# Expert stages fed by transposing DMAs, a final stage without GpSimd, and a scatter straight from SBUF

## The chip, the cores and the metric

The kernel runs on one core of a Trainium2 chip. The metric is the device time of one execution in microseconds (us). The engines are TensorE (PE; its weight loads are PEld), VectorE (DVE), ScalarE (ACT), GpSimd (POOL) and SyncE (SP, which here only issues DMAs). DMAs are issued by SP and by POOL. Line numbers (L1118) are those of the kernel before, unless a text says otherwise.

## The reference

The input x is 16 x 512 rows of 128 numbers, 8192 tokens in all. Two layers follow each other, and each computes `x = x + s * silu(f)` from the layer norm `xn` of x.

```python
xn = layernorm(x)
s = L0_attn(xn, Wq, Wk, Wv)                  # softmax attention, one head, 512 keys
g = silu(L0_ffn(xn, gate_w, gate_b, w1, b1, w2, b2))
x = x + s * g
xn = layernorm(x)
s = L1_attn(xn, W_qkv)                       # linear attention, 16 heads
g = silu(L1_ffn(xn, router_W, router_b, W1, b1, W2, b2))
x = x + s * g
```

Both `ffn` are mixtures of eight experts of which each token uses one: `y = act(xn @ w1[e] + b1[e]) @ w2[e] + b2[e]`, with 512 hidden units. In layer 0 the activation is gelu, and e is the larger index of the two best experts; in layer 1 it is relu, and y is weighted with the probability of the best expert. The output is x after layer 1.

## The kernel before, in words

Each layer has three stages, written out by hand as one program per engine, with semaphores between them. The norm stage normalises units of 1024 tokens, splits them into a high and a low float16 half (`xn16`) and finds each token's expert. The attention stage works on 512 tokens at a time; beside it POOL sorts the tokens by expert: it scatters their rows (high half, low half, token number: 258 float16) with indirect DMAs into a table `sorted_rows` in DRAM, in which every expert begins at a multiple of 256 rows. The expert stage goes through that table in MT = 39 tiles of 256 rows.

In a step of the expert stage before, SP loads a tile into `xg` (ring of 4). TensorE transposes its four 128 x 128 blocks into PSUM (`turn`, L1362), VectorE copies them to `xgt` (L1104), TensorE multiplies them with `w1` (`up`, 12 matmuls of 256 columns, L1175 to L1177 with `xgt`), ScalarE applies the activation (four L702) and makes one high half (L709), VectorE makes the other high half and the low halves (L1114, L1116, L1118), TensorE multiplies with `w2` (`down`, 24 matmuls of 128 columns, L1175 to L1177 with `h`), VectorE adds the bias into `y_sb` (two buffers, L1123) and copies the 256 token numbers to `ids` (L1129), and POOL scatters the two halves of `y_sb` by these numbers to `experts_y` in DRAM (two L511). In program order step s has turn(s), up(s-1), down(s-2) on TensorE and the copy of s, the hidden layer of s-1 and the sum of s-2 on VectorE. The bias add of a tile waits until the scatter of the tile two earlier has landed, since it writes that tile's `y_sb`.

Which expert's weights a tile takes is known only at run time. Each engine that needs it reads a stretch of `tile_expert` into registers (`experts_of`, a TENSOR_LOAD at L269): TensorE, VectorE and ScalarE run eight steps, then a loop of eight steps a turn, then the rest, and read the registers at each of these joints.

After the second expert stage comes the final stage: SP loads the 8 units of `experts_y` back, ScalarE takes silu with the gate as scale (L736; for units 1 and 3 VectorE multiplies by the gate first, L1158, and ScalarE takes one silu of the whole unit, L731), VectorE multiplies with s (L782), and the sum with x is made by POOL for the even units (L456) and by VectorE for the odd ones (L786). SP stores unit by unit.

The rows to be sorted are not scattered from `xn16` itself: for every 512 tokens POOL copies positions, rows and token numbers into staging buffers (L493, L494, L496) and waits for the copies before it issues four indirect DMAs (L500).

Of the kernel before, what the change touches and what calls it, by code (L numbers as in the profile page):

```python
# [41 lines left out]
def build(nc, x_d, wq_d, wk_d, wv_d, gate_w, gate_b, ew1, eb1, ew2, eb2, wqkv_d, router_w, router_b,  # L42
# [20 lines left out]
    ROW = 2 * D + 2  # L63
    MTP = MT + 1
# [8 lines left out]
    with ExitStack() as ctx:  # L73
# [3 lines left out]
        def sem(name):  # L77
# [4 lines left out]
        xn16 = sb("xn16", [P, NT, 2, D], F16)  # L82
# [11 lines left out]
        pool_carrier = sb("pool_carrier", [P, 3], F32)  # L94
# [9 lines left out]

        xg = sb("xg", [P, 4, 2, ROW], F16)
        wsmall = xg[:, :, :, :].rearrange("p s t n -> p (s t n)").bitcast(F32)[:, 0:6 * D].rearrange(
# [27 lines left out]
        pos_io = sb("pos_io", [P, 2, K], U32)  # L134
        row_io = w_in[:, :, :, :].rearrange("p a b n -> p a (b n)").bitcast(U32)[:, :, 0:K * ROW // 2].rearrange(
            "p a (k n) -> p a k n", k=K)
        token = sb("token", [P, NT], U32)
        ids = sb("ids", [P, 4, 2], U32)
# [21 lines left out]
        xgt = sb("xgt", [P, 2, 2, TS], F16)  # L160
# [12 lines left out]
        LOADS = [(0,), (1, 2), (3, 4), tuple(range(5, NU))]  # L173

        GATED = (1, 3)
# [28 lines left out]
                 "staged", "scat00", "scat01", "scat02", "scat03", "scat10", "scat11", "scat12", "scat13",  # L204
                 "ld0", "ld1", "ld2", "ld3", "xg_t", "xg_s", "up", "h", "h_hi", "h_hi_v", "h_lo", "down", "y_v",
                 "ids", "st0", "st1", "st2", "st3"]
# [7 lines left out]
        FIN = {n: sem(f"fin_{n}") for n in ["y_in0", "y_in1", "y_in2", "y_in3", "gated", "silu", "times_att", "added0", "added1"]}  # L214
# [31 lines left out]
        def unit_att(l, u):  # L246

            return unit_slots(1 - l, u).rearrange("p o (k d) -> p (o k) d", k=K)

# [28 lines left out]
        def _(sp_):  # L278
# [53 lines left out]
            def experts(l):  # L332
                def rows(t, s):

                    part = t[bass.ds(s * TS, TS)] if not isinstance(s, int) else t[s * TS:s * TS + TS]
                    return part.rearrange("(t p) n -> p t n", p=P)

                def step(s, j, r):

                    past(sp_, L[l]["xg_t"], s - 3)  # L340
                    past(sp_, L[l]["ids"], s - 3)
                    src = rows_d[l][bass.ds(s * TS, TS)] if not isinstance(s, int) else rows_d[l][s * TS:s * TS + TS]
                    sp_.dma_start(xg[:, r, :, :], src.rearrange("(t p) n -> p t n", p=P)).then_inc(
                        L[l][f"ld{r}"], 16)
                for p in range(2):
                    for k in range(K):
                        sp_.wait_ge(L[l][f"scat{p}{k}"], 16 * NB // 2)
                for s in range(4):
                    step(s, 0, s)
                with sp_.Fori(1, MT // 4) as j:  # L350
                    for r in range(4):
                        step(4 * j + r, j, r)
                for s in range(MT // 4 * 4, MT):
                    step(s, s // 4, s % 4)

                for r in range(4):
                    sp_.wait_ge(L[l][f"st{r}"], 32 * len(range(r, MT, 4)))
# [27 lines left out]
            def store(u):  # L385
                sp_.wait_ge(FIN[f"added{u % 2}"], u // 2 + 1)
                sp_.dma_start(unit_rows(out_d, u), unit(x_sb, u)).then_inc(s_out[u % 2], 16)
# [3 lines left out]
            for u in range(NU):  # L391
                store(u)
            for p in range(2):
                sp_.wait_ge(s_out[p], 16 * NU // 2)
# [3 lines left out]
        def _(pool):  # L398
            g = nc.gpsimd
            g.memset(pool_carrier[:], 0.0)  # L400
# [32 lines left out]

            def carry(i):

                return g.tensor_tensor(pool_carrier[:, i:i + 1], pool_carrier[:, 0:1], pool_carrier[:, 0:1], ALU.add)
# [21 lines left out]
            def norm_stage(l):  # L458
                S = L[l]

                def body(j):
# [5 lines left out]
                    for p in range(2):  # L467
                        u = 2 * j + p
                        pool.wait_ge(S["hi"], u + 1)
                        hl = unit(xn16, u)  # L470
                        g.tensor_tensor(hl[:, :, 1, :], xnf[:, p, :, :], hl[:, :, 0, :], ALU.subtract).then_inc(  # L471
                            S["lo"], 1)
# [7 lines left out]
            def scatter(l):  # L480

                pool.wait_ge(L[l]["routed"], 3)
                pool.wait_ge(s_zeroed[l], 16)

                for part in ("w1_lo", "w2_lo"):
                    pool.wait_ge(L[l][part], E)

                def body(b, j, p):

                    for k in range(K):  # L490
                        past(pool, L[l][f"scat{p}{k}"], 16 * j)
                    st = L[l]["staged"]
                    g.tensor_copy(pos_io[:, p, :], tiles(pos, b)).then_inc(st, 1)  # L493
                    g.tensor_copy(row_io[:, p, :, 0:D], tiles(xn16, b).rearrange("p k h d -> p k (h d)").bitcast(U32)  # L494
                                  ).then_inc(st, 1)
                    g.tensor_copy(row_io[:, p, :, D:D + 1], tiles(token, b).unsqueeze(2)).then_inc(st, 1)  # L496
                    pool.wait_ge(st, 3 * b + 3)
                    carry(1)
# [941 lines left out]
```

## Time and profile before

| | us |
|---|---|
| median of 3 runs | 770.19 |
| lowest and highest | 768.21, 770.66 |
| profiled execution, its own time | 765.88 |
| its span in the trace | 764.1 |
| first expert stage, from TensorE's first transposes to the landing of the last scatter | 234.2 to 371.1 |
| second expert stage, the same | 586.5 to 724.9 |
| final stage, from there to the end of the span | 724.9 to 764.1 |

The page lists for the span: PE busy 509.0, DVE 602.0, ACT 499.6, POOL 438.4 us. No engine is busy throughout; the share of an engine over the whole span says little here, since each stage has another order of engines. The two expert stages take 275 of the 764 us. In a row of the timeline the columns are start, duration, engine, line, operation, output <- input, and in brackets the idle time before it with what ended it. A matmul's duration includes its passage through the array: the pace of matmuls is read from their starts.

### The profile page before, as it was taken

Reading aid. Unit: us, or ns where it says so; the run is one execution under the profiler, and the core shown is the slowest. Engines: PE = TensorE matmul, PEld = TensorE weight load, DVE = VectorE, ACT = ScalarE, POOL = GpSimd, SP = SyncE. Lnnn points to the kernel's source line nnn. Section 1 sums busy time; section 2 is a strip of 40 time slices with the busy share of each in tenths; the row PEclk is TensorE's granted clock in tenths of the full one; section 3 lists DMA queues with packets and bytes.
Section 4 is the critical chain, followed back from the end, with each engine's and each line's share of the span. In section 5 each row is a group of like instructions: output and inputs, shape, how many; then the busy total and the mean of one; then the engine's idle time right before and its main releaser. Section 6 shows DMA issues by size and latency. Waiting matters only on the chain.

```text
span 764.1 us, 19695 instructions
## 1 busy us (share of the span) xinstructions
PE 509.0 (67%) x5739; PEld 424.4 (56%) x5740; DVE 602.0 (79%) x1482; ACT 499.6 (65%) x1127; POOL 438.4 (57%) x490
## 2 busy tenths in 40 slices
PE   1134569999998889899002334577766898899500
PEld 0134257777787889888002231455545897898500
DVE  7999797888786778677399978788887876787466
ACT  3465258888886667567256665689887666676353
POOL 2666038888501676567336642787881665766633
PEclk9975599999999999999655555899999999999955
DMA  9318901111201232222343110111111222322195
GB/s 241 112 57 340 303 23 44 45 43 43 62 1 33 74 88 73 68 70 67 100 121 111 55 57 0 39 46 42 42 42 42 70 70 70 84 76 67 35 274 165
DMA packets 77750, 64.84 MB, mean 85 GB/s; under 512 B 7962, under 2 KB 69728, under 8 KB 77696
## 3 DMA queue, kind: packets, MB, share of 16 engines
q1 hardware_dynamic: 68608, 47.27, 21.8%
q0 software_dynamic: 9088, 16.88, 6.8%
q8 instruction: 30, 0.49, 0.3%
q14 instruction: 24, 0.20, 0.1%
HBM read 32.77 MB, written 33.18 MB: 86 GB/s over the span
## 4 chain that ended last, share of the span: by engine, by line
PE 44%; DVE 32%; issue 8%; ACT 7%; DMA 4%; POOL 3%; DVEq 0%; SPq 0%; ACTq 0%; POOLq 0%
PE bank L1176 13%; PE bank L1175 12%; PE bank L1177 12%; PE bank L1262 3%; DVE x_sb L786 3%; POOL experts_y L511 3%; DVE stats L800 3%; PE bank L1362 2%; DVE ss L1028 2%; DMA experts_y<-prob,ids 2%; DVE w L263 2%; DVE nw_a L838 1%; DVE work L782 1%; ACT tv L543 1%; DVE mv L830 1%
## 5 line engine op out<-in xcount | busy, mean ns | idle before, releaser
L511 POOL DMA_INDIRECT experts_y<-prob,ids x156 | 174.4, 1118 | 138.4 <-DVE prob L1123 96.3
L702 ACT ACTIVATE pt<-bank,b 128x256 f32<-128x256 f32 x312 | 122.8, 474 | 81.5 <-PE bank L1177 57.9
L500 POOL DMA_INDIRECT sorted_rows<-w_in,pos_io x128 | 125.2, 978 | 34.4 <-issue 33.8
L1175 PE MATMUL bank<-w,h 128*128 x624 | 116.4, 220 | 4.7 <-DVE h L1118 4.7
L1176 PE MATMUL bank<-w,h 128*128 x624 | 115.6, 220 | 0.0
L1177 PE MATMUL bank<-w,h 128*128 x624 | 115.4, 220 | 0.0
L1175 PE MATMUL bank<-xgt,w 128*128 128x256 f16 x312 | 86.7, 278 | 2.1 <-DVE xgt L1104 2.1
L1177 PE MATMUL bank<-xgt,w 128*128 128x256 f16 x312 | 86.9, 278 | 0.0
L1176 PE MATMUL bank<-xgt,w 128*128 128x256 f16 x312 | 86.8, 278 | 0.0
L543 ACT ACTIVATE tv<-x_sb,shift,nw_y 128x128 f32<-128x128 f32 x112 | 44.0, 480 | 57.5 <-DVE shift L842 57.5
L1118 DVE TENSOR_TENSOR h<-pt,h 128x512 f16<-128x512 f32 x78 | 54.0, 693 | 18.5 <-ACT h L709 18.3
L1175 PEld LDWEIGHTS bank<-w,h 128*128 128x128 f16 x624 | 61.2, 98 | 7.9 <-issue 5.7
L471 POOL TENSOR_TENSOR xn<-tv,xn 128x1024 f16<-128x1024 f32 x16 | 36.9, 2308 | 48.5 <-DVE xn L816 48.5
L1176 PEld LDWEIGHTS bank<-w,h 128*128 128x128 f16 x624 | 61.1, 98 | 4.5 <-issue 0.3
L1175 PE MATMUL bank<-rw,slots 128*128 128x8 f16 x128 | 11.7, 170 | 75.6 <-ACT slots L549 69.3
L1177 PEld LDWEIGHTS bank<-w,h 128*128 128x128 f16 x624 | 61.2, 98 | 0.0
L1200 PE MATMUL bank<-ident,xn 128*128 128x128 f16 x256 | 29.1, 311 | 46.2 <-POOL xn L471 46.2
L1116 DVE TENSOR_TENSOR h<-pt,h 128x512 f16<-128x512 f32 x78 | 54.2, 695 | 2.7
L1175 PEld LDWEIGHTS bank<-rw,slots 128*128 128x128 f16 x128 | 10.5, 103 | 78.2 <-ACT slots L549 59.4
L990 DVE TENSOR_REDUCE nmax<-bank 128x1 f32<-128x512 f32 x64 | 44.1, 689 | 11.9 <-PE bank L1177 10.4
L1011 DVE TENSOR_TENSOR pt<-bank,pt 128x512 f16<-128x512 f32 x64 | 43.9, 686 | 11.9 <-ACT pt L625 9.9
L1200 PEld LDWEIGHTS bank<-ident,xn 128*128 128x128 f16 x256 | 26.2, 146 | 47.6 <-POOL xn L471 47.6
(221 smaller groups left out, 1752.4 us busy)
## 6 DMA issues: line engine op xcount, KB each, us to landing
sorted_rows<-h SPq DMA_DIRECT2D x2, 5031.0 KB, 25.6
xg<-sorted_rows SPq DMA_DIRECT2D x78, 129.0 KB, 2.2
h<-experts_y SPq DMA_DIRECT2D x10, 512.0 KB, 5.3
x_sb<-in_L_attn_x SPq DMA_DIRECT2D x8, 512.0 KB, 5.4
w_in<-in_L_ffn_w SPq DMA_DIRECT2D x16, 256.0 KB, 3.3
w_in<-in_L_ffn_W SPq DMA_DIRECT2D x16, 256.0 KB, 3.1
out<-x_sb SPq DMA_DIRECT2D x8, 512.0 KB, 4.0
experts_y<-prob,ids POOLq DMA_INDIRECT x156
```

Of the source, the lines that this page charges most:

```text
L500: g.indirect_dma_start(rows_d[l][:, :], bass.IndirectOffsetOnAxis(pos_io[:, p, k:k + 1], 0), row_io[:, p, k, :].bitcast(F16), None).then_i ...
L511: g.indirect_dma_start(y_d[l][:, :], bass.IndirectOffsetOnAxis(ids[:, s % 4, t:t + 1], 0), y_sb[:, s % 2, t, :], None, bounds_check=NT * P ...
L543: a.activation(xnf[:, p, k, :], x[:, k, :], ACT.Identity, scale=nw_y[:, n:n + 1], bias=shift[:, n:n + 1]).then_inc(S["xn"], 1)
L702: a.activation(h32[:, g, c * TS:c * TS + TS], bank[:, 2 + 2 * (r % 2) + g, c * TS:c * TS + TS], ACT.Gelu if l == 0 else ACT.Relu, bias=b1[ ...
L990: v.tensor_reduce(nmax[:, q:q + 1], bank[:, q, :], AX.X, ALU.max, negate=True).then_inc(S["rmax"], 1)
L1011: v.tensor_tensor(pt16[:, q % 2, 1, :, :], bank[:, 4 + q % 2, :].rearrange("p (k n) -> p k n", k=K), pt16[:, q % 2, 0, :, :], ALU.subtract ...
L1116: v.tensor_tensor(lo[:, 0, :], h32[:, 0, :], hi[:, 0, :], ALU.subtract).then_inc(S["h_lo"], 1)
L1118: v.tensor_tensor(lo[:, 1, :], h32[:, 1, :], hi[:, 1, :], ALU.subtract).then_inc(S["h_lo"], 1)
L1175: pe.matmul(out, left(0), right(0), start=start, stop=False)
L1176: pe.matmul(out, left(0), right(1), start=False, stop=False)
L1177: return pe.matmul(out, left(1), right(0), start=False, stop=stop)
L1200: m = pe.transpose(dst[:, h, k, :], hl[:, i * K + k, h, :], ident16[:])
```

## The change

- Step of the expert stage: SP loads a tile with a transposing DMA (`dma_start_transpose`) into `xgt`, which is now a ring of 6, and with a second DMA the 256 token numbers, single 4-byte elements at a stride of 516 bytes, into `ids`. Both count on one semaphore `ld`. The transposes on TensorE, the copy to `xgt` and the copy to `ids` on VectorE are gone. Step s has up(s), down(s-1) on TensorE, the hidden layer of s and the sum of s-1 on VectorE.
- SP's DMAs are written out for all 39 steps. The transposing DMA of step s waits for up(s-6), the DMA of the numbers for the landed scatter of step s-6.
- TensorE and VectorE run 12 steps, a loop of 12 a turn (two turns), and 3 steps; they read 12 and 11, then 13 and 12, then 4 and 4 register values. ScalarE keeps its loop of 8.
- `xn16` has rows of 258 float16 with the token number in the last two; POOL scatters from it directly, 64 indirect DMAs a layer without staging copies.
- Final stage: six semaphores for the loads instead of four, unit 5 is gated by VectorE as well, the sums with x are all on VectorE, in half units, and SP stores half units.

```diff
-        xn16 = sb("xn16", [P, NT, 2, D], F16)
+        xn16 = sb("xn16", [P, NT, ROW], F16)
-        LOADS = [(0,), (1, 2), (3, 4), tuple(range(5, NU))]
-        GATED = (1, 3)
+        LOADS = [(0,), (1,), (2,), (3,), (4,), tuple(range(5, NU))]
+        GATED = (1, 3, 5)
 # SP, expert stage
-                    sp_.dma_start(xg[:, r, :, :], src.rearrange("(t p) n -> p t n", p=P)).then_inc(
-                        L[l][f"ld{r}"], 16)
+                def step(s):
+                    j, r = s // RING, s % RING
+                    src = rows_d[l][s * TS:s * TS + TS]
+                    past(sp_, L[l]["up"], 2 * (s - RING + 1))
+                    sp_.dma_start_transpose(xgt[:, r, :, :], src[:, 0:2 * D]).then_inc(L[l][f"ld{r}"], 16)
+                    past(sp_, L[l][f"st{r}"], 32 * j)
+                    sp_.dma_start(ids[:, r, :].unsqueeze(2),
+                                  src[:, 2 * D:ROW].bitcast(U32).rearrange("(t p) n -> p t n", p=P),
+                                  allow_slow_non_contiguous=True).then_inc(L[l][f"ld{r}"], 16)
 # POOL, scatter
-                    g.tensor_copy(pos_io[:, p, :], tiles(pos, b)).then_inc(st, 1)
...
-                    carry(1)
-                    for k in range(K):
-                        g.indirect_dma_start(rows_d[l][:, :], bass.IndirectOffsetOnAxis(pos_io[:, p, k:k + 1], 0),
-                                             row_io[:, p, k, :].bitcast(F16), None).then_inc(L[l][f"scat{p}{k}"], 16)
+                for t in range(NT):
+                    past(pool, L[l][f"scat{t % 4}"], 16 * (t // 4))
+                    g.indirect_dma_start(rows_d[l][:, :], bass.IndirectOffsetOnAxis(pos[:, t:t + 1], 0),
+                                         xn16[:, t, :], None).then_inc(L[l][f"scat{t % 4}"], 16)
 # VectorE, expert stage
+                def of_sum(u, j, r, e):
+                    dve.wait_ge(S["down"], u + 1)
+                    past(dve, S[f"st{(r - 2) % RING}"], 32 * (2 * j + (r - 2) // RING + 1))
+                    v.tensor_tensor(y_sb[:, r % 2, :, :],
...
                 def step(s, j, r, e):
                     if within(s, MT):
-                        dve.wait_ge(S["xg_t"], s + 1)
...
+                        hidden(s, r)
                     if within(s - 1, MT):
+                        of_sum(s - 1, j, r - 1, e)
 # VectorE, final stage
                 for u in range(NU):
+                    times_att(u)
                     if u + 1 in GATED:
...
-                    weigh(FIN, y_last[u], u, u % 2, 1)
+                    plus_x(u)
 # TensorE, expert stage
                     if within(s, MT):
-                        turn(s, j, r)
+                        up(s, j, r, e[at + 1])
                     if within(s - 1, MT):
-                        up(s - 1, r + 1, e[at + 1])
-                    if within(s - 2, MT):
-                        down(s - 2, r, e[at])
+                        down(s - 1, r - 1, e[at])
```

On VectorE, one step inside the expert loop of the kernel before (`pt` holds the hidden layer in float32, `prob` is `y_sb`, ISA and REGISTER_ALU rows compute wait values):

```order
L1102 REGISTER_ALU
L23 ISA
L1104 COPY xgt<-bank 128x512
L1113 ISA
L1114 CAST h<-pt 128x512
L1116 TENSOR_TENSOR h<-pt,h 128x512
L1118 TENSOR_TENSOR h<-pt,h 128x512
L1123 ISA
L1123 TENSOR_TENSOR prob<-bank,b 128x256
L1129 COPY ids<-xg 128x2
```

The same step after the change:

```order
L1085 ISA
L1086 CAST h<-pt 128x512
L1087 REGISTER_ALU
L1088 TENSOR_TENSOR h<-pt,h 128x512
L1090 TENSOR_TENSOR h<-pt,h 128x512
L1096 ISA
L1096 TENSOR_TENSOR prob<-bank,b 128x256
```

Six operations have become four; the cast, the two subtractions and the sum keep their order, and the sum is now directly followed by the next step's cast.

In the final stage of the kernel before, VectorE's rows for the first four units are these (POOL has the even units' sums):

```order
L1158 TENSOR_TENSOR h<-h,gate 128x1024
L782 TENSOR_TENSOR h<-h,slots 128x1024 x2
L786 TENSOR_TENSOR x_sb<-x_sb,h 128x1024
L1158 TENSOR_TENSOR tv<-tv,gate 128x1024
L782 TENSOR_TENSOR tv<-tv,slots 128x1024 x2
L786 TENSOR_TENSOR x_sb<-x_sb,tv 128x1024
```

and after the change:

```order
L1134 TENSOR_TENSOR h<-h,slots 128x512 x2
L1150 TENSOR_TENSOR h<-h,gate 128x1024
L1141 TENSOR_TENSOR x_sb<-x_sb,h 128x512 x2
L1134 TENSOR_TENSOR h<-h,slots 128x512 x2
L1141 TENSOR_TENSOR x_sb<-x_sb,h 128x512 x2
L1134 TENSOR_TENSOR tv<-tv,slots 128x512 x2
L1150 TENSOR_TENSOR tv<-tv,gate 128x1024
L1141 TENSOR_TENSOR x_sb<-x_sb,tv 128x512 x2
L1134 TENSOR_TENSOR tv<-tv,slots 128x512 x2
L1141 TENSOR_TENSOR x_sb<-x_sb,tv 128x512 x2
```

All sums with x stand on VectorE, in halves of 512 columns, and unit 0 is multiplied before unit 1 is gated.

## Rows read from the trace of the kernel before

**Rows 1.** The page's head line.

```profile
span 764.1 us, 19695 instructions
```

**Rows 2.** Stretches: window, length, busy PE, PEld, DVE, ACT, POOL, clock, DMA share, GB/s.

```profile
242.90:369.90 127.00, 112.89 (x1479) 103.24 (x1476) 94.83 (x221) 81.91 (x185) 87.01 (x78) 0.98 0.25 70
595.80:723.70 127.90, 114.05 (x1482) 104.74 (x1479) 94.69 (x221) 80.87 (x184) 87.36 (x78) 0.97 0.25 70
```

**Rows 3.** Timeline of TensorE, transposes of three steps in a row.

```profile
243.78 0.39 PE L1362 MATMUL bank<-ident,xg 128*128 128x128 f16 x4
246.88 0.39 PE L1362 MATMUL bank<-ident,xg 128*128 128x128 f16 x4
249.76 0.39 PE L1362 MATMUL bank<-ident,xg 128*128 128x128 f16 x4
```

**Rows 4.** Timeline of TensorE, one step and the joint behind it.

```profile
253.07 0.27 PE L1175 MATMUL bank<-xgt,w 128*128 128x256 f16 x1
...
254.38 0.22 PE L1175 MATMUL bank<-w,h 128*128 x1
...
255.66 0.22 PE L1177 MATMUL bank<-w,h 128*128 x1
257.78 0.39 PE L1362 MATMUL bank<-ident,xg 128*128 128x128 f16 x4 [1.90 <-issue]
```

**Rows 5.** Timeline of POOL in the first expert stage.

```profile
250.59 1.35 POOL L511 DMA_INDIRECT experts_y<-prob,ids  x1 [0.30 <-issue]
252.24 0.98 POOL L511 DMA_INDIRECT experts_y<-prob,ids  x1 [0.30 <-issue]
...
259.49 0.98 POOL L511 DMA_INDIRECT experts_y<-prob,ids  x1 [0.30 <-issue]
263.11 0.98 POOL L511 DMA_INDIRECT experts_y<-prob,ids  x1 [2.64 <-DVE prob L1123]
```

**Rows 6.** Timeline of VectorE over the same steps.

```profile
250.38 0.69 DVE L1118 TENSOR_TENSOR h<-pt,h 128x512 f16<-128x512 f32 x1 [0.23 <-ACT h L709]
250.99 0.42 DVE L1123 TENSOR_TENSOR prob<-bank,b 128x256 f32<-128x256 f32 x1
...
251.39 0.42 DVE L1104 COPY xgt<-bank 128x512 f16<-128x512 f16 x1
251.87 0.43 DVE L1114 CAST h<-pt 128x512 f16<-128x512 f32 x1
```

**Rows 7.** Line L269: operation, count, ns min/median/max, first and last start.

```profile
L269 PEldq TENSOR_LOAD <-tile_expert x10: 1076/2228/2306, 232.9 to 689.5; - x10
```

**Rows 8.** DMA issues: names, queue, count, KB each, median us to landing.

```profile
xg<-sorted_rows SPq DMA_DIRECT2D x78, 129.0 KB, 2.2
...
out<-x_sb SPq DMA_DIRECT2D x8, 512.0 KB, 4.0
...
rw<-in_L_ffn_gate_w SPq DMA_DIRECT2D x1, 4.0 KB, 3.4
```

**Rows 9.** Line L343: SP's time for issuing one tile's load.

```profile
L343 SPq DMA_DIRECT2D xg<-sorted_rows x78: 368/373/476, 205.7 to 705.8; - x78
```

**Rows 10.** Chain that ended last, a scatter from its issue to its landing.

```profile
722.76 2.12 DMA experts_y<-prob,ids
```

**Rows 11.** Groups by line: the staging copies, busy us, mean ns.

```profile
L494 POOL COPY w_in<-xn 128x512 uint32 (+1 forms) x32 | 19.6, 612 | 0.0
```

**Rows 12.** Timeline of VectorE in the final stage.

```profile
733.20 1.23 DVE L1158 TENSOR_TENSOR h<-h,gate 128x1024 f32<-128x1024 f32 x1 [12.50 <-DMA tv<-experts_y]
734.35 2.43 DVE L782 TENSOR_TENSOR h<-h,slots 128x1024 f32<-128x1024 f32 x2
...
754.69 3.25 DVE L786 TENSOR_TENSOR x_sb<-x_sb,w 128x1024 f32<-128x1024 f32 x1
```

**Rows 13.** Timeline of ScalarE in the final stage.

```profile
729.59 2.44 ACT L736 ACTIVATE h<-h,gate 128x128 f32<-128x128 f32 x8 [13.30 <-DMA h<-experts_y]
```

**Rows 14.** Timeline of POOL in the final stage.

```profile
753.60 3.25 POOL L456 TENSOR_TENSOR x_sb<-x_sb,w 128x1024 f32<-128x1024 f32 x1 [2.29 <-DVE w L782]
```

More of the change, by code:

```diff
@@ L63, in build @@
     ROW = 2 * D + 2
+    RING = 6
+    TURN = 2 * RING
     MTP = MT + 1
@@ L332, in experts @@
             def experts(l):
[L333 to L342, printed above, removed]
-                    sp_.dma_start(xg[:, r, :, :], src.rearrange("(t p) n -> p t n", p=P)).then_inc(
-                        L[l][f"ld{r}"], 16)
-                for p in range(2):
-                    for k in range(K):
[L347 to L357, printed above, removed]
+                def step(s):
[7 more added lines that the diff above has]
+                                  allow_slow_non_contiguous=True).then_inc(L[l][f"ld{r}"], 16)
+                for i in range(4):
+                    sp_.wait_ge(L[l][f"scat{i}"], 16 * NT // 4)
+                for s in range(MT):
+                    step(s)
+                for r in range(RING):
+                    sp_.wait_ge(L[l][f"st{r}"], 32 * len(range(r, MT, RING)))
             def load_y(l, u, slot, loaded):
@@ L518, in _ @@
                 experts(l)
-            for u in range(0, NU, 2):
-                add_up(FIN, u, y_last[u])
         @block.scalar
@@ L730, in final @@
                         act.wait_ge(FIN["gated"], GATED.index(u) + 1)
-                        a.activation(y, y, ACT.Silu).then_inc(FIN["silu"], 1)
-                        continue
-                    act.wait_ge(*y_in(u))
+                    else:
+                        act.wait_ge(*y_in(u))
                     gates = unit(gate, u)
-                    for k in range(KU):
-                        last = a.activation(y[:, k, :], y[:, k, :], ACT.Silu, scale=gates[:, k:k + 1])
-                    last.then_inc(FIN["silu"], 1)
+                    for h in range(2):
+                        part = slice(KH * 2 * h, KH * 2 * h + KH * 2)
+                        if u in GATED:
+                            a.activation(y[:, part], y[:, part], ACT.Silu).then_inc(FIN["silu"], 1)
+                            continue
+                        for k in range(part.start, part.stop):
+                            last = a.activation(y[:, k, :], y[:, k, :], ACT.Silu, scale=gates[:, k:k + 1])
+                        last.then_inc(FIN["silu"], 1)
             norm_stage(0)
@@ L1096, in experts, with hidden @@
                 S = L[l]
+                def hidden(u, r):
+                    hi, lo = (h16[:, r % 2, n, :, :].rearrange("p (g c) n -> p g (c n)", g=2) for n in range(2))
+                    past(dve, S["down"], u - 1)
+                    dve.wait_ge(S["h"], 4 * u + 2)
+                    v.tensor_copy(hi[:, 0, :], h32[:, 0, :]).then_inc(S["h_hi_v"], 1)
+                    dve.wait_ge(S["h_hi_v"], u + 1)
+                    v.tensor_tensor(lo[:, 0, :], h32[:, 0, :], hi[:, 0, :], ALU.subtract).then_inc(S["h_lo"], 1)
+                    dve.wait_ge(S["h_hi"], u + 1)
+                    v.tensor_tensor(lo[:, 1, :], h32[:, 1, :], hi[:, 1, :], ALU.subtract).then_inc(S["h_lo"], 1)
```

169 lines of the change are left out of this document (72 added, 97 removed).

## The prediction

> **What bounds the kernel now.** I read the page's head for the span [rows 1], then the table of stretches for the two expert stages, then the timelines of TensorE, POOL and VectorE inside one of them, and last the final stage. The head gives 764.1 us; the execution itself took 765.9. The stretches show that from POOL's first to its last scatter an expert stage takes 127 us at a clock of 0.97 to 0.98 of full speed, so at the level of 2.4 GHz. TensorE is busy for 113 of them, VectorE for 95, POOL for 87 and ScalarE for 82 [rows 2]. TensorE is nearest to its limit, yet a stage of 39 steps has 3.26 us a step, and the timeline shows two different parts in that.
>
> Inside a block of eight steps TensorE's transposes follow each other after 3.10 and 2.88 us, so 2.99 a step [rows 3]. A step's own matmuls start over 2.65 us: the 12 `up` take 254.38 - 253.07 = 1.31, the 24 `down` 255.66 - 254.38 = 1.28 and one interval more, 1.34. Four transposes at the interval of a `down` matmul, 0.056, add 0.22 [rows 4]. The sum is 2.87, what the shorter interval has; every other step loses 0.2 more.
>
> At the joint between blocks TensorE stands from its last matmul at 255.66 to 257.78, 2.1 us [rows 4], most of it the read of nine register values, whose median is 2.2 us [rows 7]. There are four such joints in a stage. POOL shows them too: it waits 2.64 us for VectorE's sum [rows 5].
>
> POOL has almost no room of its own. A scatter instruction takes 0.98 us and 0.30 pass to the next, so a pair needs 2 x 1.28 = 2.57. But the second of a pair takes 1.35 in the middle of a block [rows 5]. It started at 250.59 while L1118 was running until 251.07 [rows 6], and its surplus of 0.37 is the 0.48 that L1118 still had less 0.11. The scatter at 252.24 started while only the last 0.06 of a cast was left, and took 0.98; the one at 259.49 took 0.98 as well. I read this as: POOL must wait where one of VectorE's operations between two SBUF tiles is under way as it starts.
>
> **The step.** TensorE loses the transposes: 2.65 us remain, 2.65 to 2.85 with the loss of every other step. VectorE loses the copy of 0.42 and the small copy of the numbers; cast, two subtractions, sum remain, some 2.2 us [rows 6]. ScalarE is unchanged at 82 / 39 = 2.1. POOL loses nothing: 2.57 and its waits. So POOL takes over, and the wait must be worked out anew. It starts a pair 0.8 us after the sum has ended (251.41 to 252.24), so 1.2 after the sum's start, and its second instruction 2.5 to 2.57 after it. L1118 starts 0.61 before the next sum [rows 5, 6], which for a step of 2.8 us is 2.2 after this one, and it runs to 2.9. The second instruction then finds 0.3 to 0.4 of L1118 left and waits 0.2 to 0.3. That closes at a step of 2.57 + 0.23 = 2.80. The lower bound is TensorE's 2.65, the upper the present 2.99.
>
> Of the 39 steps about five at the ends are fill and drain, which change little. The block gains 34 x (2.99 - 2.80) = 6.4 us a stage, 12.9 in both.
>
> **The joints.** Four of 2.1 us become three: two with 13 register values, one with 4. Nine values cost 2.1; in proportion, 13 would cost 3.0, and with a fixed part not more than 2.1. I take 2.6, and 1.2 for the last: 6.4 instead of 8.4, 2.0 a stage and 4.0 in both. Bounds: 3.0 + 3.0 + 1.5 to 2.1 + 2.1 + 0.9, so 0.9 to 3.3 a stage. VectorE's reads stand behind the same step as TensorE's and lie under its wait, as now. ScalarE's joints at 8, 16 and 32 lose the cover of TensorE's; it has 0.7 us of room a step, and I cost them at nothing (bound: 1 us each, 6 in all).
>
> **The start of a stage** loses the first transposes and copy, 0.4 + 0.4 and a handover of 0.3 [rows 4, 6], and pays for reading 12 values instead of 7: in proportion to the joint's 2.1 for nine 1.2, with a fixed part down to nothing; I take 0.4. That is 0.7 a stage, 1.4 in both.
>
> **The loads.** They are what no row of before shows. A tile's load lands after 2.2 us and holds SP for 0.37 [rows 8, 9]. Now there are two DMAs a step, one that transposes and one of 256 single elements. The lower bound of their cost is nothing: they are issued when up(s-6) and the scatter of s-6 are done, over two steps, some 6 us, before TensorE needs them, and the second landing of 2.2 us fits. The upper bound is a queue that handles them one after the other, each at a landing time. Even a 4 KB load of 32-byte pieces took 3.4 us [rows 8], and a step that waited for one such landing would be 3.4 us long. I take nothing, since the nearest row, the same 128 KB, leaves 0.6 us even if loads did not overlap at all. SP waits for the scatter of s-6 with the next transposing DMA queued behind that wait; this costs the next step's load some of its lead and nobody else waits for SP.
>
> A second path goes through the landing. The sum of tile u waits for the scatter of u-2: 1.28 to its second instruction, 2.1 to the landing [rows 10], 0.42 for the sum, 0.8 to POOL, 4.6 us for two steps. At 2.3 a step it is hidden; it would set the pace of 2.8 if landings grew by 1.0 us.
>
> For the transposes the Trainium skill has two rules that pull apart. "VectorE: DVE Perf Modes", section "The three transpose paths", gives 1309 ns for a 128 x 128 block by DMA and 390 by TensorE; four blocks in a row would be an estimated 5.2 us a step and some 160 us lost. "Advanced Engine Details and Errata", section "X-Bar Transpose (TRN2)", says that transposing DMAs are as fast as others, by which the loads cost nothing. No trace here shows either.
>
> **The scatter of rows.** POOL saves its staging copies, of which the largest are 19.6 us in both layers [rows 11], and ends earlier. Attention hides it before and after. I cost it at nothing; a faster VectorE beside it could give up to 3 us.
>
> **The final stage.** VectorE now works from 733.20 to 754.69 + 3.25 = 757.94. Its sums take 3.25 us because POOL makes its own at the same time, also 3.25; its products take 1.21 [rows 12, 14]. Without POOL I price a half operation at 0.64, between half of 1.21 and the 0.69 of L1118 with the same 512 columns [rows 6, 12]: 32 x 0.64 + 3 gates of 1.22 = 24.1 us. It can start when ScalarE has finished the first half of unit 0, at 729.59 + 1.22 = 730.8 [rows 13]; with 0.6 of waiting for the second half it ends at 755.5, 2.4 earlier. The last store is half a unit; of the 4.0 us of a whole one [rows 8] I take 0.9 off (0 to 2). Sum 3.3, bounds 1.5 to 6.
>
> **Sum**: 12.9 + 4.0 + 1.4 + 3.3 = 21.6 us, so 744.3 for an execution like the profiled one. The median of the runs is 770.2, 4.3 above it; I forecast by the same difference and round to 748.
>
> **Rivals.**
> 1. The step keeps its 2.99 us. For it: POOL's wait shifts with VectorE's order, and after the change a first instruction may meet L1118 as well; longer landings would do the same by the second path. Against: the same wait would have to come out at the same size by chance. Gains 12.9 less: 761.
> 2. TensorE sets the step at 2.65: POOL's instructions fall between VectorE's operations and take 0.98 each, as at 259.49. Against: only 0.08 us of room. 34 x 0.15 x 2 = 10 more: 738.
> 3. The slower side: the loads set the step. SP's queue handles a transposing DMA and one of single elements one after the other, and a step needs as long as they do together. The first six tiles are loaded ahead, so 33 steps a stage pay. The gain of 21.6 is used up at 2.8 + 21.6 / 66 = 3.13 us a step; at the 3.4 of the small load the time is 748 + 66 x 0.6 = 788. For it: 256 elements of 4 bytes are as many pieces as the whole tile had before. Against: lead of six tiles, and the plain load of a tile needs 2.2. The skill's 1309 ns a block speaks for it, its other rule against.
> 4. The change does not do what it says at the joints: reading 13 values takes as much longer as there are more, and ScalarE's joints show. 4 less for the joints, 6 more for ScalarE: 758. This lies with rival 1.
>
> **Chances.** Forecast 0.44 (740 to 757), rivals 1 and 4 together 0.24 (757 to 767), rival 2 0.16 (731 to 740), rival 3 0.16 (770 to 800). A difference under 0.3%, 767.9 to 772.5, could not be told from no change. Faster: 0.44 + 0.16 and nearly all of rivals 1 and 4, 0.79. Same 0.06, from the edges of 1 and 3. Slower 0.15. The range for 8 in 10 is 732 to 770: it leaves out most of rival 3 and a rest of rival 2.
>
> **What would show it.** Step: no more gaps of 2.99 between the first `up` matmuls of neighbouring steps but 2.8, with POOL back to back (0.30 between instructions) and second instructions of 1.1 to 1.25 us. Joints: three pauses of TensorE, two of about 2.6. Loads: `up` never waits for a DMA to `xgt` or `ids`; if it does for over 0.3 us a step, rival 3 is right and the forecast wrong. Final stage: VectorE's half sums at 0.64, and its last operation some 31 us after the last scatter has landed. A step of 2.99 or more with unhurried loads would make the step's term wrong.

## The result, and the profile after

The changed kernel takes 745.6 us (median of four runs, 742.7 to 752.0) where the kernel before takes 769.2 beside it: a ratio of 0.971 [0.963, 0.978]. The forecast was 748. The total came out, but its terms did not. The four runs of the changed kernel spread over 9 us and the profiled one, 747.7 us, is among the slower, so the gain is 23.6 us by the medians and 18.1 us by the two traces. The profiled execution has this span, 18.1 us under [rows 1]:

```profile
span 746.0 us, 18280 instructions
```

Both traces are cut at the same events: the last matmul of softmax attention, the first `up` of an expert stage, the landing of its last scatter, and the start of the last eight matmuls of linear attention.

| stretch | before | after | change | forecast |
|---|---|---|---|---|
| start to softmax attention's last matmul | 233.3 | 233.8 | +0.5 | 0 |
| from there to the first `up`, first stage | 2.0 | 0.8 | -1.2 | -0.7 |
| first expert stage to its last landing | 135.8 | 131.5 | -4.3 | -8.4 |
| landing to linear attention's last eight matmuls | 214.2 | 210.1 | -4.1 | 0 |
| from there to the first `up`, second stage | 3.1 | 1.2 | -1.9 | -0.7 |
| second expert stage to its last landing | 136.6 | 136.7 | +0.1 | -8.4 |
| last landing to the end | 39.2 | 31.9 | -7.3 | -3.3 |

The expert stages, for which the loads and the loops were rewritten, gave 4.2 us of a forecast 16.9. The table of stretches after, from POOL's first to its last scatter (columns as in [rows 2]), shows the first stage 4.6 us shorter and the second no shorter, with 13 us less of VectorE's work in each and a lower clock:

```profile
242.60:365.00 122.40, 110.14 (x1334) 97.99 (x1331) 82.13 (x149) 81.65 (x184) 83.22 (x78) 0.95 0.37 71
584.90:713.00 128.10, 111.23 (x1338) 98.24 (x1334) 81.72 (x149) 80.52 (x183) 82.57 (x78) 0.95 0.36 68
```

**An undisturbed block.** TensorE's timeline, first matmuls of `up` (from xgt) and `down` (from h) of three steps, as [rows 3, 4]:

```profile
289.33 0.27 PE L1167 MATMUL bank<-xgt,w 128*128 128x256 f16 x1
290.64 0.22 PE L1167 MATMUL bank<-w,h 128*128 x1
292.18 0.27 PE L1167 MATMUL bank<-xgt,w 128*128 128x256 f16 x1
293.49 0.22 PE L1167 MATMUL bank<-w,h 128*128 x1
295.01 0.27 PE L1167 MATMUL bank<-xgt,w 128*128 128x256 f16 x1
296.32 0.22 PE L1167 MATMUL bank<-w,h 128*128 x1
297.91 0.27 PE L1167 MATMUL bank<-xgt,w 128*128 128x256 f16 x1
```

The step is 2.86 us, not 2.80: `up` takes its 1.31, but each `down` takes 1.52 to 1.59, not the 1.34 of [rows 4]. Over the whole trace (the last `down` of each stage left out) the median is 1.57, and in the kernel before it was 1.47: 1.34 was among its shortest there.

**A disturbed block.** In the second stage VectorE's sum waits for the landing of a scatter, and TensorE's `down` waits behind it. VectorE's timeline, TensorE's, and two scatters of the chain of waits:

```profile
597.78 0.69 DVE L1090 TENSOR_TENSOR h<-pt,h 128x512 f16<-128x512 f32 x1
600.67 0.42 DVE L1096 TENSOR_TENSOR prob<-bank,b 128x256 f32<-128x256 f32 x1 [2.19 <-DMA experts_y<-prob,ids]
```

```profile
602.88 0.22 PE L1167 MATMUL bank<-w,h 128*128 x1 [1.20 <-DVE h L1090]
```

```profile
595.77 4.68 DMA experts_y<-prob,ids
606.41 3.66 DMA experts_y<-prob,ids
```

From issue to landing a scatter took 3.7 to 4.7 us here where [rows 10] has 2.12. But [rows 10] is the last scatter of a stage, and after the change the last one took 2.12 too. Inside the stages of the kernel before, the chain has long landings as well:

```profile
350.46 4.81 DMA experts_y<-prob,ids
716.59 3.47 DMA experts_y<-prob,ids
```

Over all 78 tiles (the second scatter of each, by the semaphore increments in the traces, of which some records are missing) the median landing is 2.57 us before and 2.54 after. What changed is the number of long ones: 7 landings took over 3.0 us before, 17 after. In all VectorE waited 21.9 us for landings (29 times), before the change 6.0 (4 times).

**A joint.** TensorE's timeline, then the table of stretches over the same time:

```profile
307.78 0.22 PE L1167 MATMUL bank<-w,h 128*128 x1
...
312.82 0.39 PE L1167 MATMUL bank<-xgt,w 128*128 128x256 f16 x1 [3.27 <-issue]
...
315.35 0.31 PE L1167 MATMUL bank<-w,h 128*128 x1
...
316.89 0.27 PE L1167 MATMUL bank<-xgt,w 128*128 128x256 f16 x1
```

```profile
306.00:309.00 3.00, 3.00 (x42) 2.71 (x40) 2.45 (x6) 2.35 (x6) 1.97 (x2) 1.00 0.31 66
309.00:312.80 3.80, 0.55 (x10) 0.38 (x7) 1.59 (x3) 0.69 (x2) 2.83 (x3) 0.94 0.56 121
312.80:315.40 2.60, 2.58 (x13) 1.84 (x14) 0.04 (x1) 0.84 (x2) 1.18 (x2) 0.50 0.29 66
```

The pause is 3.27 us, not 2.6, and behind it the granted clock is 0.50, the level of 1.2 GHz, so the 12 `up` take 2.53 in place of 1.31. From 306.47 to 319.64 three steps take 13.17 us, 4.6 more than at 2.86 each. The first stage's joints lose 5.4, 4.6 and 0.8, together 10.8; by the same count (steps of 2.99) the four before lost 2.4, 2.6, 3.8 and 2.0, together 10.8. In the second stage it is 12.4 against 12.2. Nothing was gained. The reads behind it, and SP's issue of a transposing load (as [rows 7, 9], ns min/median/max):

```profile
L270 PEldq TENSOR_LOAD <-tile_expert x8: 858/2124/3387, 233.4 to 694.6; - x8
```

```profile
L339 SPq DMA_TRANSPOSE xgt<-sorted_rows x78: 1186/1187/2613, 189.0 to 693.1; - x78
```

**The final stage**, VectorE's timeline (as [rows 12]) and the store (as [rows 8]):

```profile
719.54 0.69 DVE L1134 TENSOR_TENSOR h<-h,slots 128x512 f32<-128x512 f32 x1 [11.22 <-ACT h L719]
...
722.46 1.28 DVE L1141 TENSOR_TENSOR x_sb<-x_sb,h 128x512 f32<-128x512 f32 x2
723.66 1.29 DVE L1134 TENSOR_TENSOR h<-h,slots 128x512 f32<-128x512 f32 x2
...
741.59 1.29 DVE L1141 TENSOR_TENSOR x_sb<-x_sb,w 128x512 f32<-128x512 f32 x2
```

```profile
out<-x_sb SPq DMA_DIRECT2D x16, 256.0 KB, 3.3
```

Two halves follow each other in 1.20. VectorE ends 28.8 us after the last landing at 714.06, before 33.1.

### The profile page after: what moved, and what is told of

Same layout as the page of the kernel before. It is cut to its first block, busy times and chain, and to the rows that moved or that the text cites. A ratio compares the mean times of both kernels' runs of the same rounds, so it can differ in the third digit from the quotient of the medians.

```text
span 746.0 us, 18280 instructions
## 1 busy us (share of the span) xinstructions
PE 502.4 (67%) x5427; PEld 411.5 (55%) x5428; DVE 568.4 (76%) x1347; ACT 498.4 (67%) x1123; POOL 379.4 (51%) x358
## 4 chain that ended last, share of the span: by engine, by line
PE 34%; DVE 32%; ACT 12%; issue 9%; DMA 6%; POOL 4%; DVEq 1%; ACTq 1%; POOLq 0%; SPq 0%
PE bank L1167 10%; PE bank L1168 10%; PE bank L1169 9%; POOL experts_y L492 4%; DMA experts_y<-prob,ids 4%; PE bank L1254 3%; DVE stats L783 3%; ACT pt L681 2%; DVE w L264 2%; DVE h L1090 2%; DVE ss L1011 2%; DVE x_sb L769 1%; DVE nw_a L821 1%; DVE work L765 1%; ACT h L688 1%
## 5 line engine op out<-in xcount | busy, mean ns | idle before, releaser
L492 POOL DMA_INDIRECT experts_y<-prob,ids x156 | 165.8, 1063 | 171.4 <-DVE prob L1096 127.0
L481 POOL DMA_INDIRECT sorted_rows<-xn,pos x128 | 122.9, 960 | 84.5 <-DVE pos L942 46.1
L1167 PE MATMUL bank<-w,h 128*128 x624 | 121.6, 222 | 8.3 <-DVE h L1090 8.3
L1169 PE MATMUL bank<-w,h 128*128 x624 | 119.7, 222 | 0.0
L1168 PE MATMUL bank<-w,h 128*128 x624 | 119.5, 222 | 0.1
L1167 PE MATMUL bank<-xgt,w 128*128 128x256 f16 x312 | 87.4, 280 | 14.5 <-issue 10.8
L1167 PEld LDWEIGHTS bank<-w,h 128*128 128x128 f16 x624 | 61.8, 99 | 17.4 <-issue 15.2
L1086 DVE CAST h<-pt 128x512 f16<-128x512 f32 x78 | 35.8, 459 | 43.5 <-ACT pt L681 42.3
L1168 PEld LDWEIGHTS bank<-w,h 128*128 128x128 f16 x624 | 61.7, 99 | 5.4 <-issue 0.3
L1169 PEld LDWEIGHTS bank<-w,h 128*128 128x128 f16 x624 | 61.9, 99 | 0.0
L994 DVE TENSOR_TENSOR pt<-bank,pt 128x512 f16<-128x512 f32 x64 | 43.9, 686 | 12.4 <-ACT pt L604 11.0
```

The source lines that it names most:

```text
L481: g.indirect_dma_start(rows_d[l][:, :], bass.IndirectOffsetOnAxis(pos[:, t:t + 1], 0), xn16[:, t, :], None).then_inc(L[l][f"scat{t % 4}"], 16)
L492: g.indirect_dma_start(y_d[l][:, :], bass.IndirectOffsetOnAxis(ids[:, r, t:t + 1], 0), y_sb[:, s % 2, t, :], None, bounds_check=NT * P - 1 ...
L994: v.tensor_tensor(pt16[:, q % 2, 1, :, :], bank[:, 4 + q % 2, :].rearrange("p (k n) -> p k n", k=K), pt16[:, q % 2, 0, :, :], ALU.subtract ...
L1167: pe.matmul(out, left(0), right(0), start=start, stop=False)
L1168: pe.matmul(out, left(0), right(1), start=False, stop=False)
L1169: return pe.matmul(out, left(1), right(0), start=False, stop=stop)
```

## The experiments

There are two theories: (A) landings hold up the sums, since there are only two buffers for them; (B) the register reads and the clock behind them eat the joints. Their rivals are that POOL's waits set the pace, and that a read has a fixed price. Ratios are to the kernel before, run beside.

**Four buffers for the sums.**

```diff
-        y_sb = prob[:, :, 0:2 * D].rearrange("p s (t d) -> p s t d", t=2)
+        y_sb = prob[:, :, :].rearrange("p s (b t d) -> p (s b) t d", b=2, t=2)
-                    past(dve, S[f"st{(r - 2) % RING}"], 32 * (2 * j + (r - 2) // RING + 1))
+                    past(dve, S[f"st{(r - 4) % RING}"], 32 * (2 * j + (r - 4) // RING + 1))
```

> The changed kernel with four buffers for the sums in place of two, so that the sum of tile u waits for the scatter of u-4 to land, no longer of u-2. Theory A (the transposing and the element-wise loads lengthen the landing of POOL's scatters, and with two buffers VectorE's sum, and TensorE behind it, wait for that landing): VectorE's 21.9 us of waits for landed scatters go, TensorE's pauses of 0.4 to 1.2 us inside the blocks of the second expert stage go (there are four), all blocks run at the 2.86 us a step that the undisturbed block of the first stage has instead of 3.06 and 3.09, and the first joint of each stage loses 1 to 2 us. Together 5 to 8 us, so 738 to 741. Rival (POOL's own waits set the pace, and the landings only fill what is idle anyway): the sums go earlier, the scatters don't, and the time stays 745 +- 1.

739.3 us (738.0 to 740.6), ratio 0.962 [0.959, 0.965]. VectorE waits for no landing. The stretches of the two stages:

```profile
243.00:365.60 122.60, 110.14 (x1333) 97.90 (x1330) 82.38 (x149) 81.61 (x183) 85.14 (x78) 0.95 0.34 71
584.80:703.90 119.10, 107.03 (x1338) 95.39 (x1335) 81.47 (x149) 80.46 (x183) 85.40 (x78) 0.99 0.35 73
```

The second stage is 9 us shorter, the first as long as it was: the two buffers held up the second stage, and that stage alone. The run doesn't show what made landings long.

**Reads in groups of four.**

```diff
-                    e = experts_of(pe, TURN * j - 1, TURN + 1)
+                    e = experts_of(pe, TURN * j - 1, 5)
                     for r in range(TURN):
+                        if r and r % 4 == 0:
+                            e += experts_of(pe, TURN * j + r, 4)
```

(VectorE's 12 likewise in 4, 4, 4.)

> The changed kernel with each loop's register read of TensorE (13 values) and VectorE (12) cut into three reads of 5, 4, 4 and 4, 4, 4, one ahead of each four steps. Theory B (the price of a read goes by its number of values, about 0.25 us each, and the long pause of 3.2 to 3.5 us costs again what the clock falls after it: the 12 first matmuls after it start over 2.53 us in place of 1.31): the pauses become three of about 1.1 us in place of one of 3.3, the matmuls behind them keep the full clock, and the four long joints give back 1.2 to 2.4 us each: 737 to 741. Rival (a read has a price of its own of some 0.9 us whatever it fetches, as the shortest reads here, 0.86 to 1.09 us for 4, 5 and 12 values, would have it, and the rest of the 3.3 us is the loop's joint itself): 8 more reads a stage-pair at 0.9 us, so 750 to 754.

731.3 us (730.8 to 732.0), ratio 0.951 [0.949, 0.954]: 14.3 us off, more than B had asked for. TensorE's reads at the loop's start and in its middle:

```profile
L270 PEldq TENSOR_LOAD <-tile_expert x1: 1267/1267/1267, 268.1 to 268.1; - x1
```

```profile
L270 PEldq TENSOR_LOAD <-tile_expert x1: 349/349/349, 281.8 to 281.8; - x1
```

A read of four costs 0.35, not the 1.1 expected, and behind the read of five the clock stays (TensorE's pause there is 1.07):

```profile
269.80:272.50 2.70, 2.66 (x30) 2.24 (x31) 1.34 (x4) 1.60 (x5) 2.09 (x3) 1.00 0.57 126
```

**The final stage alone**, on the kernel before (the diff's parts on LOADS, GATED, `store` and both `final`).

> The kernel before with the changed final stage alone (halves, three gated units, VectorE alone, stores of half a unit). The prediction's term: 3.3 us, so 766 against a median of 769. By the profile of the changed kernel the stretch from the last landing to the end is 31.9 us where it was 39.2: if that belongs to the final stage alone, this run gains 7.3 us, 762, and its stretch from the last landing to the end is 32 us. Rival (part of the 7.3 comes from the loads or the scatter): 764 to 766.

760.8 us (759.2 to 762.5), ratio 0.990 [0.987, 0.993]; from the last landing to the end 32.2 us. The 7 us belong to this part.

**The scatter of rows alone**, on the kernel before (the parts on `xn16`, `unit_hl` and `scatter`).

> The kernel before with the changed scatter of rows alone (rows with their number as they lie in SBUF, no copies ahead of it). The prediction's term: nothing, with up to 3 us. By the profile of the changed kernel the stretch from the landing of the first expert stage to the last matmul of the linear attention is 210.1 us where it was 214.2, and softmax attention ends 0.5 us later: if the scatter alone does this, the run is 3.5 to 4 us faster, 765 to 766, and the gain lies in the linear attention, where VectorE's and POOL's operations met. Rival (the gain comes from another part): 769 +- 0.7.

761.5 us (760.4 to 762.8), ratio 0.991 [0.988, 0.994]: 5 to 9.5 us by the runs, 4.5 by the two profiled spans. In linear attention the first round of VectorE's work on `ss` begins at 465.3 us in both traces and the last at 578.0 before and 574.2 here: 3.9 us, all of it behind the norm stage. Groups by line, one of VectorE's small operations in linear attention, before and here:

```profile
L1041 DVE SCALAR_TENSOR_TENSOR ss<-ss 128x64 f32<-128x64 f32 x30 | 8.1, 270 | 1.0
```

```profile
L1027 DVE SCALAR_TENSOR_TENSOR ss<-ss 128x64 f32<-128x64 f32 x31 | 7.0, 225 | 1.1
```

Three such lines lost 45, 33 and 9 ns an operation, some 2.7 us in 31 rounds. The trace before shows where: an operation of L1041 took 602 ns when it overlapped one of POOL's staging copies (3 of 32) and 233 when it did not, L1032 357 (7 of 32) against 211. Without the copies both take what they took beside none, 225 and 211. The rest of the 5 to 9.5 us is not explained.

**Both fixes, in loops and written out.** The second has the 39 steps without loops:

```diff
+                e = []
+                for s in range(MT + 1):
+                    if s % 4 == 0 and s < MT:
+                        e += experts_of(pe, s, min(4, MT - s))
+                    step(s, s // TURN, s % TURN, e, s - 1)
```

> Four buffers for the sums and the register reads in groups of four, together. With the reads in groups alone the time was 731.3, and its trace still has 21.2 us of VectorE waiting for landed scatters and pauses of TensorE of 0.2 to 0.8 us inside the blocks behind them. If landing and reads are two separate prices (A and B), the run takes 6 us off again: 724 to 727. If the landings only hurt where a joint has thrown POOL and VectorE out of step, little is left: 729 to 732.

727.3 us (726.5 to 728.0), ratio 0.948 [0.945, 0.950]: 4.0 less than with the reads alone, between the two expectations.

> As the run with both edits, but the loops over blocks of twelve steps of TensorE and VectorE are written out (39 steps with constant numbers, a read of four values ahead of each fourth). A read of four in the middle of a block took 0.34 us on TensorE, one of five at a loop's start 1.27 and one of 13 there 3.3. If the loop's start is what makes a read long, every read is 0.34 here and the pauses of 1.3 to 1.6 us at steps 12 and 24 go: 3 to 4 us less than the run with both edits in loops, 721 to 723. If the written-out code brings stalls of its own (more instructions to load), there are new pauses with no read in them, and the time is no less.

721.0 us (720.5 to 721.2), ratio 0.939 [0.937, 0.941]: this beats both kernels. Nearly every read is a short one. The run changes two things at once, for every read now also begins at a place in `tile_expert` (the number of the first tile that is read) that is a multiple of four; the next run tells them apart. TensorE's reads, then clock and length of both stages, and POOL's timeline, now back to back at 5.76 for two steps:

```profile
L270 PEldq TENSOR_LOAD <-tile_expert x20: 327/332/921, 233.6 to 669.2; - x20
```

```profile
242.60:354.60 112.00, 106.20 (x1337) 95.60 (x1334) 81.75 (x149) 81.80 (x184) 84.52 (x78) 1.00 0.42 78
574.40:686.20 111.80, 106.17 (x1337) 95.33 (x1334) 80.94 (x149) 80.50 (x183) 86.38 (x78) 0.99 0.41 78
```

```profile
604.74 1.29 POOL L492 DMA_INDIRECT experts_y<-prob,ids  x1 [0.30 <-issue]
606.33 0.98 POOL L492 DMA_INDIRECT experts_y<-prob,ids  x1 [0.30 <-issue]
...
610.50 1.29 POOL L492 DMA_INDIRECT experts_y<-prob,ids  x1 [0.30 <-issue]
```

**Written out with reads of 13**, two buffers.

> The changed kernel with its loops written out and the register reads in three groups of 13, with two buffers. It tells what makes a read long. If it is the number of values: reads of 13 at steps 13 and 26 take 3.2 us, and the span stays near 746. If it is the loop's start: they take about 1 us (0.07 to 0.09 a value, as the first read of a stage has, 12 values in 0.86 to 1.04), no stretch of half clock follows, and the span is 730 to 736.

743.6 us (one run), span 741.9. The loop is not what makes a read long, and neither is the number of values alone. Both of these reads of TensorE fetch 13 values, the first from place 0, the second from place 13 of `tile_expert`:

```profile
L270 PEldq TENSOR_LOAD <-tile_expert x1: 1300/1300/1300, 233.7 to 233.7; - x1
```

```profile
L270 PEldq TENSOR_LOAD <-tile_expert x1: 3388/3388/3388, 272.3 to 272.3; - x1
```

The changed kernel has the counterpart, a read of only four values, from place 35:

```profile
L270 PEldq TENSOR_LOAD <-tile_expert x1: 1085/1085/1085, 347.9 to 347.9; - x1
```

The loops of the changed kernel read TensorE's 13 values from 11 and 23. In the run with split reads TensorE's fours begin at 16, 20, 28 and 32 and take 0.33 to 0.35; VectorE's begin at 11, 15 and 19 and so on and take some 1.0. So that run changed the places as well as the numbers. All reads of all traces follow one pattern by place, told in the last section.

**Which load lengthens the landings?** Two runs, one with plain loads (the diff), one without the load of numbers:

```diff
-                    sp_.dma_start_transpose(xgt[:, r, :, :], src[:, 0:2 * D])
+                    sp_.dma_start(xgt[:, r, :, :], src[:, 0:2 * D].rearrange("(t p) n -> p t n", p=P))
```

> The changed kernel with plain loads in place of the transposing ones: the same 128 KB of a tile in rows of 512 bytes, not transposed, so the products are of the wrong numbers; nothing else differs. It tells which of the two loads lengthens the landings. If the transposing DMA does: the landing of a scatter goes back to 2.1 us in the middle (2.4 in the changed kernel, up to 3.6), VectorE's waits for it fall from 21.9 to about 6 us, and the span falls by 4 to 7 us. If the element-wise load of the numbers does, none of that moves by more than a quarter, and the span stays at 746 +- 3.

> The changed kernel without the element-wise load of the rows' numbers: POOL scatters by numbers that lie in SBUF from the start (plain row numbers, so rows go to the wrong places and padding rows are written too). It is the counterpart of the run with plain loads, whose span was 738.5 where the changed kernel's is 746.0, with the pauses in the blocks of the second stage gone. If the transposing DMA alone lengthens the landings, nothing moves here: waits of VectorE for landings 20 to 24 us, pauses of TensorE of about 1 us in the second stage's blocks, span 743 to 748. If the 256 single elements have their share, the waits fall to 10 to 15 us and the span to 738 to 742.

The spans are 738.5 and 741.4. VectorE's waits for landings stayed, 22.4 and 23.8 us, and so did the long landings: 15 and 18 of 78 over 3.0 us, with medians of 2.56 and 2.63. Without the transpose the longest pause of TensorE within a block of the second stage was 0.2; without the numbers 1.3 remained. So neither load alone makes the long landings. The pauses speak for the transposing load, but each is one run, and both loads were not taken out together.

**One scatter a step** (the written-out kernel; `for t in range(1)` in POOL's loop).

> The written-out kernel with four buffers, but POOL scatters only the first half of each tile's rows (the other half of the result is left out; the result tensors are filled from the input ahead of time, which costs some us early on). Its pace was 2.86 to 2.88 us a step with POOL back to back. If POOL sets that pace, the step falls to TensorE's 2.65 to 2.70 now that POOL needs one instruction of 1 to 1.3 us a step, and an expert stage is 6 to 8 us shorter. If VectorE or ScalarE's chain sets it, it stays at 2.85.

716.8 us, one run. The step stays at 2.87 on average, with TensorE busy throughout. Table of stretches, then TensorE's timeline of two steps:

```profile
255.00:315.00 60.00, 59.94 (x752) 54.17 (x750) 45.05 (x84) 46.00 (x106) 21.63 (x21) 1.00 0.42 70
```

```profile
601.29 0.27 PE L1162 MATMUL bank<-xgt,w 128*128 128x256 f16 x1
...
602.72 0.22 PE L1162 MATMUL bank<-w,h 128*128 x1
...
604.36 0.27 PE L1162 MATMUL bank<-xgt,w 128*128 128x256 f16 x1
...
605.67 0.22 PE L1162 MATMUL bank<-w,h 128*128 x1
...
607.01 0.27 PE L1162 MATMUL bank<-xgt,w 128*128 128x256 f16 x1
```

POOL is not what holds the step. One `down` takes 1.64, the next 1.34. In the slow one the first nine intervals between matmuls are 0.06 to 0.13, and 0.055 after that.

**Final stage and scatter together**, on the kernel before.

> The kernel before with the changed final stage and the changed scatter of rows, without the new loads and loops. Alone they gave 7.8 and 7.1 us. If they add, 753 to 755. The changed kernel stands at 745.6, so the loads and the loops would be worth 8 to 9 us, where I forecast 12.9 + 4.0 + 1.4 = 18.3.

755.1 us (753.6 to 756.6), ratio 0.983 [0.979, 0.987]. They add. The loads and loops are worth the rest, 9.5 us, a half of what I had put on them; by the table of stretches, which goes by the slower profiled run, it is 7.3.

**`down` one step later**, written out, four buffers.

```diff
-                    if within(s - 1, MT):
-                        down(s - 1, r - 1, e[at])
+                    if within(s - 2, MT):
+                        down(s - 2, r - 2, e[at - 1])
```

> The written-out kernel with four buffers (721.0), with TensorE's down of tile s-2, no longer of s-1, behind the up of tile s, and VectorE's sum one step later to match. With POOL's second scatter left out the step stayed at 2.87 us and TensorE was busy for 101.85 of 102.10 us, yet each second down took 1.64 us where the other took 1.34: it starts on a wait of 0.2 us for VectorE's rest, and its first twelve matmuls then follow each other by 0.11 us instead of 0.055. If that wait (one step from up to down is too short for ScalarE's and VectorE's part) is what makes the slow down, then all downs here take 1.34 to 1.4. The step can then fall only as far as POOL lets it: its instructions stood back to back at 5.76 us for four, 2.88 a step, with 0.5 us of that in waits for VectorE's operations that move with the order; so 2.75 to 2.88, and 712 to 721. If the slow downs stay, they are the matmuls' own and the time stays 721 +- 1 or rises by the step more of fill at each stage's start (2 x 2.65).

745.7 us (740.3 to 749.4), ratio 0.971 [0.966, 0.975]: 25 us slower, which no theory had. TensorE's timeline and the table of waits (us, times, longest):

```profile
600.80 0.28 PE L1160 MATMUL bank<-xgt,w 128*128 128x256 f16 x1 [0.28 <-DMA ids<-sorted_rows]
602.12 0.22 PE L1160 MATMUL bank<-w,h 128*128 x1
...
603.55 0.27 PE L1160 MATMUL bank<-xgt,w 128*128 128x256 f16 x1
604.86 0.22 PE L1160 MATMUL bank<-w,h 128*128 x1
...
607.88 0.28 PE L1160 MATMUL bank<-xgt,w 128*128 128x256 f16 x1 [1.52 <-DMA ids<-sorted_rows]
```

```profile
PE bank L1160 <- DMA ids<-sorted_rows: 25.3, 33, 1.9
```

Where it doesn't wait, `down` takes 1.43 (602.12 to 603.55) and the step 2.75, as the latency theory wanted; over the whole trace the median `down` is 1.38, where the written-out kernel has 1.55. But the scatter now comes a step later, the numbers' load waits for the scatter of six tiles earlier, and `up` waits for that load, 33 times. `up` does not use the numbers: it waits because both loads count on one semaphore. Two semaphores were not tried.

## Why the forecast came out, and where its steps failed

Two terms were too large by 12.7 us together (16.9 forecast for step and joints, 4.2 found), three too small by 9.3 (start, scatter, final stage): the sum came out by chance.

- **The step** (12.9 forecast; about 4 in the first stage, none in the second). The failed sentence is "So POOL takes over". The pace of 2.86 lay near the 2.80 and between the bounds, but the run with one scatter a step kept 2.87. TensorE holds it: I took its `down` as 1.34 from the one step in [rows 4] and kept 2.65 as its need, though I saw that "every other step loses 0.2 more". That loss is in `down`: the 1.31 of `up` and a `down` of 1.52 to 1.59 make the 2.86. The slow `down` stands behind a short wait for VectorE's rest of the hidden layer; with a step more of slack the median `down` fell from 1.55 to 1.38, though that run had waits of its own. In the written-out kernel POOL too stands back to back, so both bounds meet at 2.87.
- **The second path** (hidden, "it would set the pace of 2.8 if landings grew by 1.0 us"). It did hold up the second stage, though most landings did not grow. I took 2.1 from the last scatter of a stage [rows 10], where the median over all tiles was 2.57 already: the path is 5.1 us for two steps, not 4.6. Two steps of 2.99 left it 0.9 us, two of 2.86 leave 0.6, and landings over 3.0 us went from 7 to 17 of 78. Four buffers are worth 6.3 us, and 4.0 beside the short reads. Why there are more long landings stays open; neither load alone explains it.
- **The joints** (4.0 forecast, none found). For these reads the mechanism, a price that grows with the values, was right; the size was off. Nine values take 2.2 to 2.3 and 13 take 3.2 to 3.4, in proportion, where I had taken 2.6, and I had no price for the clock behind the longer pause. That is rival 4, without its part on ScalarE. What the forecast did not ask is why ScalarE's reads of eight took 0.55 in the same trace: they begin at multiples of four, the long ones do not. Reads of 5, 4 and 4 give 14.3 us.
- **The start** (1.4 forecast, 3.1 found): the first read of 12 values takes 0.86 to 1.04, so it costs nothing over the 7 of before (1.08 to 1.26).
- **The loads** (nothing): right, `up` waits for no load in the changed kernel. Rival 3 was a question of lead, and the run with `down` a step later shows how little was left. The rules of the Trainium skill fare as follows. A step of 2.86 with four blocks transposed in it is far from the estimated 5.2 that follows from the 1309 ns a block of "VectorE: DVE Perf Modes", section "The three transpose paths", in the Trainium skill. The Trainium skill's page "Advanced Engine Details and Errata", section "X-Bar Transpose (TRN2)", says that transposing DMAs are as fast as others. For TensorE it came to that, since it never waited. By the traces a transposing load is slower: it lands after 2.9 us (median, by the semaphore increments of the run without numbers) against 2.2 for the plain load before [rows 8], and holds SP for 1.19 us against a median of 0.47 with plain loads.
- **The scatter** (nothing, up to 3; 3.6 in the trace, 7.1 by the runs alone). "Attention hides it" was right for POOL's own time and wrong for what POOL's copies do to VectorE beside it. Why the runs show more than the trace stays open.
- **The final stage** (3.3 forecast, 7.3 found). VectorE's end came 4.2 earlier after the landing, against 2.4, with halves at 0.60 instead of 0.64 and a start 5.5 us after the landing. The store's tail was mis-sized: from VectorE's end to the end of the span it took 6.2 before and 3.1 now, 3.1 off instead of 0.9.

## What to carry to other kernels

A pace has to be read over many steps: one step's shortest time is not an engine's need, and an engine that is busy throughout may still hold a wait in its slow half. A landing time has to be read in the middle of a stage: the last scatter of a stage landed in 2.1 us, the typical one in 2.6, and so two buffers had less room than the forecast gave them. Where a kernel reads indices into registers, let each read begin at a multiple of four. A forecast that is right in its sum should still be taken apart, for here the fixes in what had been over-priced gave as much again as the change itself.

## What the runs showed of the hardware

- Reading expert numbers from `tile_expert` in SBUF into registers: in all traces here the price goes by the place where the read begins. From a multiple of four, each four values take some 0.28 us and what is left over some 0.25 each: 4 values mostly 0.33 to 0.35 (TensorE and VectorE), 8 values 0.55 (ScalarE, in its loop), 12 values 0.86 to 1.04, 13 values 1.12 and 1.30. From any other place each value takes some 0.25: 4 values 0.96 to 1.2, 5 values 1.27 to 1.36, 9 values 2.2 to 2.4, 13 values 3.2 to 3.4. The first read of a kernel takes some 0.2 more. Engine, loop and written-out code make no difference beyond this. No run changed the place of a read and nothing else. "Runtime: NRT & Kernel Launch" of the Trainium skill, section "Instruction fetch mechanics", gives some 200 ns a register for loads of registers, which its terms describe as loads from HBM; by it 13 would be an estimated 2.6 and 4 an estimated 0.8. The measured numbers decide: dearer from most places, cheaper from a multiple of four.
- After a pause of 3.27 us the granted clock was 0.50, after one of 1.07 it stayed 1.00. Before the change it was 0.51 (310.8 to 313.3) behind one joint of the first stage, after a pause of 2.08, and stayed 1.00 behind another, after 2.13.
